# A two-network graph kernel: attribute tiles worked ahead of both attention loops, logits scattered before the gathers, and the third layer's block and norms rearranged

### Which function is being tuned?

```python
N, E = 2500, 40000          # nodes, edges (sorted by dst); D = 256 columns
def gat_conv(x, src, dst, W, a_s, a_d, b, heads, ch):      # with a self loop for each node
    h = (x @ W).reshape(-1, heads, ch)
    al_s = jnp.einsum('nhc,hc->nh', h, a_s)
    al_d = jnp.einsum('nhc,hc->nh', h, a_d)
    e = jax.nn.leaky_relu(al_s[src] + al_d[dst], 0.2)
    m = jax.ops.segment_max(e, dst, num_segments=N)
    ex = jnp.exp(e - m[dst])
    denom = jax.ops.segment_sum(ex, dst, num_segments=N)
    return jax.ops.segment_sum((ex / denom[dst])[:, :, None] * h[src], dst, num_segments=N) + b

h = jnp.maximum(_layernorm(x), 0.0)
h1 = relu(gat_conv(h, ..., W1, heads=4, ch=64))            # layer a
x = x + gat_conv(h1, ..., W2, heads=1, ch=256)             # layer b
h = jnp.maximum(_layernorm(x), 0.0)                        # layer c: the edge network
m1 = (h @ W_node + b_node)[src] * (edge_attr_64 @ W_dist + b_dist)
m2 = edge_attr_128 @ W_edge + b_edge
m = jnp.tanh(jnp.concatenate([m1, m2], axis=1) @ W_comb)
s = jax.ops.segment_sum(m, dst, num_segments=N)
x = x + s / jnp.linalg.norm(s, axis=1, keepdims=True)
```

### Which lines change?

- A class keeps the attribute work. 16 tiles of layer a and 8 of layer b are worked before the loop: in a after the edge weights have been transposed, in b between the node picks. In the loop, step v works tile v+16 (v+8). ScalarE copies these tiles before it takes the exponential of the self loops.
- The edge weights are kept as soon as they are transposed; the self loops' multiplication of the node table is spread over the first 8 steps of the loop.
- The first occurrence of each node is found in three parts beside the node tiles 13 to 15 of the first projection; the logits are scattered ahead of all gathers (before, 6 gathers came first). 44 instead of 40 gathers go before the node maxima in layer a. The zero fills come ahead of the broadcasts.
- The load of x in layer b comes after the first turn of the loop's stores, and its bias is added one tile a turn instead of in the last 8 steps.
- Layer c's projection and loop share one block, and its first 8 loads of products come before the projection. In its last 19 steps GpSimd makes the one-hots, and the norms are taken for 5 node tiles at a time, three groups' reductions inside the steps.

```diff
@@ constants
-ROLLED = 19
+ROLLED = 17
+AHEAD_A, AHEAD_B = 2, 1
-FIRST_GATHERS = 6
-NOW_A, NOW_B = 40, 46
+NOW_A, NOW_B = 44, 46
@@ prepare_edges: beside(dve, v)
+        elif 13 <= v < 16:
+            find_starts(dve, v - 13)
...
+        if part == 0:
+            dve.wait_ge(rows_in, 16 * NT)
+            link(dve.tensor_tensor(cmp, bcast(node_f, [[1, NT], [0, TE]]), rows, ALU.subtract))
+        elif part == 1:
+            link(dve.tensor_scalar(cmp, cmp, 0.0, 1.0, ALU.max, ALU.min))
+        elif part == 2:
+            link(dve.tensor_reduce(count, cmp, AX_X, ALU.add))
...
@@ edge_weights, scalar
         for n in range(HALVES // 2, HALVES):
             store_halves(act, n)
+        attributes.copy_ahead(act)
         act.wait_ge(self_ready, 1)
         act.activation(self_x, self_e, ACT.Exp).then_inc(self_done, 1)
@@ edge_weights, tensor
+                if i % 2 and NT - i < 2 * TURN * attributes.ahead:
+                    attributes.work_ahead(k, pe, TURN * attributes.ahead - (NT - i) // 2 - 1)
...
                 last.then_inc(ex_turned, 1)
+            for u in range(TURN * attributes.ahead):
+                attributes.work_ahead(k, pe, u)
@@ edge_weights, vector
         if by_tile:
+            keep_weights(dve)
             dve.wait_ge(max_in, 16 * NT)
...
-        for h in range(H):
-            loop = table[:, :, h * (D // H + 1):(h + 1) * (D // H + 1)]
-            dve.tensor_tensor(loop, loop, bcast(self_x[:, :, h], [[H, NT], [0, D // H + 1]]), ALU.mult)
...
+    def self_loop(dve, i):
+        loop = table[:, i, :].rearrange("p (h c) -> p h c", h=H)
+        dve.tensor_tensor(loop, loop, bcast(self_x[:, i, :], [[1, H], [0, D // H + 1]]), ALU.mult)
@@ Attributes
+    def work_ahead(self, k, pe, u):
+        if u == 0:
+            self.turn(k, pe, 0, 0, 0)
+        if u + 1 < TURN * self.ahead:
+            self.turn(k, pe, u + 1, (u + 1) % TURN, (u + 1) // TURN)
+        self.products(k, pe, u, u % TURN)
...
+    def copy_ahead(self, act):
+        n = TURN * self.ahead
+        self.copy_turned(act, 0, 0)
+        for u in range(n):
+            if u + 1 < n:
+                self.copy_turned(act, u + 1, (u + 1) % TURN)
+            self.copy_parts(act, u, u % TURN, u // TURN)
@@ sum_messages, tensor
-                if still(v, tiles):
-                    turn(v, s, it)
+                u = v + TURN * ahead
+                if still(u, tiles):
+                    attributes.turn(k, pe, u, s, it + ahead)
@@ sum_messages, vector
+                if isinstance(v, int) and v < TURN:
+                    for i in range(s * NT // TURN, (s + 1) * NT // TURN):
+                        self_loop(dve, i)
...
-                if first_tile > 0 and isinstance(v, int) and v >= STEPS - TURN:
-                    for i in range(s * NT // TURN, (s + 1) * NT // TURN):
-                        dve.wait_ge(x_in, 16)
-                        dve.tensor_tensor(k.x[:, i, :], k.x[:, i, :], k.b2[:, :], ALU.add)
+                if first_tile > 0 and s == TURN - 1 and (not isinstance(it, int) or 0 < it <= NT):
+                    dve.wait_ge(x_in, 16)
+                    x_tile = k.x[:, bass.ds(it - 1, 1), :].rearrange("p a c -> p (a c)")
+                    dve.tensor_tensor(x_tile, x_tile, k.b2[:, :], ALU.add)
@@ attention_layer, gpsimd
             if inputs:
-                pool.wait_ge(stored, all_stored)
-                pool.wait_ge(k.tile_src_ready, 1)
-                for v in range(FIRST_GATHERS):
-                    rows.gather(k, pool, table_dram, v)
                 pool.wait_ge(k.start_ready, 1)
                 pool.wait_ge(k.zero_out, 64)
@@ edge_network
+        def place_late(pool, v):
+            at_least(pool, summed, v + 1 - MSGS)
+            for n in range(2):
+                last = pool.tensor_scalar(onehot[:, v % MSGS, n, :], k.iota_n[0:TE, :], step_dst[:, v, n:n + 1], None,
+                                          ALU.is_equal)
+            last.then_inc(late_onehot, 1)
...
-            for i in range(0, NT, FEW):
-                act.wait_ge(added, STEPS)
-                act.activation(square[:, i:i + FEW, :], acc[:, i:i + FEW, :], ACT.Square).then_inc(square_ready, 1)
-            act.wait_ge(squared, 1)
-            act.activation(norm, norm, ACT.Sqrt).then_inc(rooted, 1)
+            for g in range(FEWS):
+                few = slice(FEW * g, FEW * (g + 1))
+                act.wait_ge(added, final_after(g) + 1)
+                act.activation(square[:, few, :], acc[:, few, :], ACT.Square).then_inc(square_ready, 1)
+                act.wait_ge(squared, g + 1)
+                act.activation(norm[:, few], norm[:, few], ACT.Sqrt).then_inc(rooted, 1)
...
+                    for g in range(FEWS):
+                        if isinstance(v, int) and v == final_after(g) + 4:
+                            reduce(g)
+                        if isinstance(v, int) and v == final_after(g) + 7:
+                            finish(g)
```

More of the change, by code:

```diff
@@ L625, in compare_scalar, with find_starts, compare_rest @@
         act.activation(part.bitcast(FP8), away, ACT.Relu, bias=1.0, scale=-1.0, saturate=False).then_inc(k.hot_rest, 1)
-    def find_starts(dve):
+    def find_starts(dve, part):
         link = links[0]
[L630 to L640, removed]
+        if part == 0:
[5 more added lines that the diff above has]
+            link(dve.tensor_reduce(count, cmp, AX_X, ALU.add))
+            link(dve.tensor_copy(whole_i, count))
+            dve.tensor_tensor(has, count, whole_i, ALU.is_equal)
+            link(dve.scalar_tensor_tensor(start, node_tile_f, float(TE), whole_i, ALU.mult, ALU.add))
+            dve.scalar_tensor_tensor(k.start_at[:, :], has, float(SKIP), start, ALU.mult, ALU.add).then_inc(k.start_ready, 1)
+    def compare_rest(dve):
+        for i in range(EARLY_HALVES, 2 * EARLY_SHARES):
+            compare(dve, i)
+    return rest_tensor, beside, compare_scalar, compare_rest
 def at_least(eng, sem, value):
@@ L1103, in edge_weights @@
         ps_rows = [k.bank[i][:, 0:4 * P].rearrange("p (i n) -> p i n", i=4) for i in range(5)]
-        ps_node = [k.bank[4 + i][:, 0:EC] for i in range(PICKS)]
+        ps_node = [k.bank[2 + i][:, 0:EC] for i in range(NODE_PICKS)]
     own, own_d = full[:, 0:H, :], full[:, H:W, :]
@@ L1145, in _, with load_ahead @@
             sp.dma_start(max_rows_dram.rearrange("(p j) h -> p j h", j=EC), max_rows).then_inc(max_out, 16)
+        def load_ahead():
+            sp.wait_ge(rows_read, groups)
+            for g in range(2):
+                attributes.load(k, sp, g, g)
+        if not by_tile:
+            load_ahead()
         sp.wait_ge(ex_ready, 1)
@@ L1152, in _ @@
             sp.dma_start(ex_v, ex_rows.rearrange("(p c) h q -> p c h q", c=KEYS)).then_inc(ex_in, 16)
-        sp.wait_ge(rows_read, groups)
-        for g in range(2):
-            attributes.load(k, sp, g, g)
+            load_ahead()
     @block.gpsimd
@@ L1162, in _ @@
         pool.wait_ge(stored, all_stored)
-        already = FIRST_GATHERS if find_starts else 0
-        for v in range(already, gathered):
-            if v == already + 4:
+        if compare_rest:
+            pool.wait_ge(k.tile_src_ready, 1)
+        for v in range(gathered):
+            if v == 4:
                 pool.wait_ge(alpha_out, 16)
-                if find_starts:
+                if compare_rest:
                     pool.wait_ge(k.tables_ready, 1)
@@ L1214, in _ @@
             share = g * G // SHARE
[L1215 removed]
+            if compare_rest and g * G % SHARE == 0:
                 if share < EARLY_SHARES:
@@ L1258, in _, with keep_weights @@
             last.then_inc(ex_turned, 1)
+    def keep_weights(dve):
+        for h in range(H):
+            dve.wait_ge(ex_turned, h + 1)
+            if by_tile:
+                last = dve.tensor_copy(step_ex[:, :, h], ex_ps[h].rearrange("p r c -> p (r c)"))
+            else:
+                last = dve.tensor_copy(step_ex, ex_ps[h].rearrange("p c v n -> p (c v n)"))
+        last.then_inc(k.ex_used, 1)
     def mark_rows(dve, link):
@@ L1365, in _ @@
             fold[1](dve)
+        attributes.set_ones(dve)
         if by_tile:
+            keep_weights(dve)
             dve.wait_ge(max_in, 16 * NT)
@@ new lines, in edge_weights, with __init__ @@
+    return self_loop
+class Attributes:
+    def __init__(self, k, name, first_tile, ahead):
+        self.first_tile, self.ahead = first_tile, ahead
+        bytes_of_x = (NT - 1) * D - ATTRS
+        if first_tile == 0:
+            room = k.x[0:TE, 0:NT - 1, :].rearrange("p i c -> p (i c)")[:, bytes_of_x:]
+            products = Room(k.work[:, :])
+        else:
+            room = k.hot[0:TE, 0:4 * ATTRS].bitcast(FP32)
+            products = Room(k.hot[:, 4 * ATTRS:8 * ATTRS].bitcast(FP32))
+        self.sb = room.rearrange("p (g n t c) -> p g n t c", g=2, n=2, t=GROUP)
+        self.turned_sb = products.take(DE, [2, 2, P])
+        self.parts = products.take(P, [2, PAIR, D + HID])
+        self.used = products.at
```

(127 more changed lines are left out.)

104 lines of the change are left out of this document (44 added, 60 removed).

### What did one profiled run look like?

The page is one execution under the profiler, slowest core; times in us unless marked ns, Lnnn a source line. Parts: engine busy times, 40 slices in busy tenths (PEclk is TensorE's granted clock), DMA queues, the critical chain, the costliest instruction groups (busy, mean ns, idle before and its releaser), DMA issues. The chain is left out here.

```text
span 1549.1 us, 31175 instructions
## 1 busy us (share of the span) xinstructions
PE 1228.0 (79%) x7734; PEld 955.2 (62%) x7735; DVE 954.3 (62%) x2286; ACT 502.9 (32%) x1111; POOL 1012.8 (65%) x1049
## 2 busy tenths in 40 slices
PE   2592199998888986759899998985688888888884
PEld 2492077776666775647777777763466666666663
DVE  8899466665555654574444444458466666666667
ACT  1790033333333322013333333312333333333331
POOL 5277776777777617775777777720577777777740
PEclk9796589999999997679999999997899999999997
DMA  7624378887777814467888788830677677777632
GB/s 203 200 69 142 85 206 239 248 254 232 222 221 221 232 58 101 107 197 212 239 239 237 231 242 237 240 99 7 193 205 205 204 205 205 206 207 202 205 118 67
DMA packets 242854, 288.20 MB, mean 186 GB/s; under 512 B 77322, under 2 KB 216183, under 8 KB 242047
## 3 DMA queue, kind: packets, MB, share of 16 engines
q1 hardware_dynamic: 186873, 176.99, 37.3%
q0 software_dynamic: 43008, 105.58, 25.7%
q10 hardware_dynamic: 12906, 4.81, 1.4%
HBM read 212.98 MB, written 74.63 MB: 186 GB/s over the span
## 5 line engine op out<-in xcount | busy, mean ns | idle before, releaser
L1573 PE MATMUL bank<-ring,work 128*128 x1408 | 386.7, 400 | 44.1 <-issue 28.4
L1792 POOL DMA_INDIRECT ring<-node_dram,tile_src x314 | 299.5, 954 | 170.6 <-issue 164.2
L258 POOL DMA_INDIRECT ring<-atable_dram,tile_src x314 | 311.5, 992 | 125.0 <-issue 89.3
L258 POOL DMA_INDIRECT ring<-btable_dram,tile_src x314 | 304.2, 969 | 108.7 <-issue 85.4
L1573 PEld LDWEIGHTS bank<-ring,work 128*128 128x128 f32 x1408 | 244.0, 192 | 108.8 <-issue 83.5
L1509 ACT ACTIVATE work<-bank 128x384 f32<-128x384 f32 x313 | 153.8, 491 | 435.7 <-PE bank L1552 430.5
L1596 DVE TENSOR_TENSOR nodes<-bank,nodes 128x260 f32 (+1 forms) x352 | 149.5, 425 | 230.7 <-PE bank L1573 228.2
L1856 PE MATMUL bank<-ring,work 128*128 x704 | 193.5, 401 | 41.6 <-ACT ring L1808 41.6
L1856 PEld LDWEIGHTS bank<-ring,work 128*128 128x128 f32 x704 | 120.6, 189 | 114.6 <-issue 104.6
L1551 PE MATMUL bank<-w_edge_comb,work 128*128 128x256 f32 x626 | 188.6, 382 | 0.0
L1895 DVE TENSOR_TENSOR work<-bank,ring 128x512 f32<-128x512 f32 x157 | 108.6, 692 | 123.6 <-PE bank L1845 109.5
(11 more groups left out here) (253 smaller groups left out, 1490.3 us busy)
## 6 DMA issues: line engine op xcount, KB each, us to landing
ring<-parts_dram SPq DMA_DIRECT2D x157, 384.0 KB, 3.6
parts_dram<-work SPq DMA_DIRECT2D x156, 384.0 KB
x_nodes<-in_edge_attr_dram SPq DMA_DIRECT2D x40, 256.0 KB
hot<-in_edge_attr_dram SPq DMA_DIRECT2D x38, 256.0 KB
x_nodes<-in_edge_attr_dram SPq DMA_DIRECT2D x40, 128.0 KB
ring<-atable_dram,tile_src POOLq DMA_INDIRECT x314, 3.6
ring<-btable_dram,tile_src POOLq DMA_INDIRECT x314, 3.9
ring<-node_dram,tile_src POOLq DMA_INDIRECT x314
```

What stands on the lines that cost most here:

```text
L258: pool.indirect_dma_start(self.ring[:, t % (2 * RING), :], None, table_dram, bass.IndirectOffsetOnAxis(ap=k.tile_src[:, t:t + 1], axis=0)) ...
L1573: last = pe.matmul(ps[b], onehot[:, s % MSGS, n, :], pair[:, n * cols:(n + 1) * cols], start=n == 0, stop=n == 1)
L1792: pool.indirect_dma_start(node[:, q % HELD, n, :], None, table_dram, bass.IndirectOffsetOnAxis(ap=k.tile_src[:, t:t + 1], axis=0)).then_in ...
```

### What were the times without the change?

| | |
|---|---|
| time, median of 3 runs | 1549.22 us (1547.3 to 1549.3) |
| the profiled execution: its time, its span | 1550.8 us, 1549.1 us |
| TensorE busy | 1228.0 us (79%) |
| VectorE busy | 954.3 us (62%) |
| ScalarE busy | 502.9 us (32%) |
| GpSimd busy | 1012.8 us (65%) |
| granted TensorE clock, mean | 0.925 of full speed |

### What did the forecast say?

TensorE and GpSimd's gathers bind loops a and b at nearly the same pace, a projection-and-stores chain layer c's start, unoverlapped norms the end. Sum: 2 - 10 - 4 - 10 = -22 us, so 1527 us; range 1511 to 1545.

### Did it help?

Faster: a run takes 1.3% less time than it did.

The changed kernel takes 1528.85 us (median of 4 runs, 1528.35 to 1530.97) against 1549.26 us for the kernel before (4 runs): a ratio of 0.9873, 95% interval 0.9856 to 0.989, so 20 us faster. The profiled execution spans 1529.2 us against 1549.1.

The account below looks back on a forecast made before the run.

Parts of the forecast that it names:

- The forecast's 7 us for layer b's tiles: Layer b's loop, bound by TensorE: 8 tiles worked ahead at 0.85 us each, 7 us less.
- The 5 us for the bias: Layer b's last steps, where VectorE was the slower engine: about 5 us less from the bias additions leaving them.
- The 2 us of longer preamble: Before layer b's loop: the longer preamble takes 2 us back, leaving layer b a net gain of 10 us.
- Layer a, forecast 2 us slower: Layer a: loop starts a few us later, 14 us of TensorE time given back, but gathers bind; net 2 us slower.
- The search for starts: Layer a, before VectorE's picks: moving it wins only about 2 us; inside the projection it costs about 5.
- Layer c's start, forecast 4 us: Start of layer c: one block and products loaded beforehand, 4 us less.
- The tail: From 1528.9 us to the span's end: 20 us of norms standing alone, about 10 remain, so 10 us less.
- the one-hots on GpSimd should keep up with about 0.9 us a step: Layer c's last steps: GpSimd making the one-hots keeps pace at about 0.9 us a step.

Follow-up runs that it names:

- a second pair of runs: Changed kernel without layer b's tiles ahead, load of x before the loop's stores: 1536.46 us; the same with the bias in the last 8 steps too: 1539.66 us.

### Why was the prediction right?

**The outcome.** The kernel went from 1549.26 to 1528.85 us; 1527 was forecast. The main cause is layer b: its loop, from the first scatter (the matmuls that add gathered rows to nodes) to the last addition, went from 376.0 to 361.2 us. Eight attribute tiles were worked before that loop, between node picks (products that TensorE makes and VectorE reads) during which TensorE otherwise waits for VectorE, and the loop is TensorE's. With those 8 tiles put back into the loop, and the load of x kept ahead of it, the loop took 369.4 us and the kernel 1536.5 us: 8.2 us of loop, 1.0 us a tile, the difference of a step with a tile (2.16 us) and one without (1.11 us) in the trace. A second part is the addition of layer b's bias, which left the last 8 steps: the end of the loop, from the 161st addition on, took 20.9 us before and 16.9 after, and 20.9 again when the bias was put back. The whole loop was 2.1 us longer in that run, and 2.3 us in a second pair of runs; the rest is chance differences elsewhere in the loop, 1.4 us of them in steps 32 to 47, where the changed kernel's granted clock was 0.96 and the other's 1.00. With tiles and bias both put back the loop took 371.7 us, so 4.3 us of the 14.8 were won by neither. Of these, 2.7 lie in steps 128 to 151, where two more turns of 8 steps are written out instead of looped over: the 16 steps there took 33.1 us against 35.0. That is read from the traces; no run undid it alone. The other 1.6 us are within what two traces differ by: layer a's loop, with equal code, took 364.8 to 367.1 us in six of them. The self loops spread over the first steps and the products' buffer in another place were not tried alone.

**The forecast's 7 us for layer b's tiles** was right, with a size of step that came from layer a: it counted 0.85 us a tile (1.96 less 1.11), layer b's was 1.05, since its steps with tiles take 2.16 us. **The 5 us for the bias** were 4.0 at the end of the loop, and 2.1 and 2.3 over whole loops. **The written-out turns** were not in the forecast. **The 2 us of longer preamble**, the stretch before layer b's loop, didn't appear: the picks ended 5.7 us later (678.2 against 672.5), and the multiplication of the whole table by the self loops' weights (5.6 us) was gone from the path. The picks took 22.1 us instead of 17.4, and still 21.6 with no tiles ahead, so the tiles themselves cost them 0.5 us. The other 4.2 came with the node picks' banks, two now instead of four, with VectorE waiting 0.4 to 0.5 us for TensorE between them; that the banks are the reason is argued, not shown. The first scatter came at 683.0 against 683.1 us. In all 14.8 instead of 10.

**Layer a, forecast 2 us slower,** came out even: its last scatter started at 567.4 against 567.1 us. That the gathers bind was right. The loop started 5.9 us later, TensorE had 16 tiles less to do in it, and the time wasn't gained, because GpSimd's gathers carry that loop: it found the ring of gathered rows full, waited 19.7 us instead of 9.0, and issued its last gather at 543.6 instead of 537.1 us. The time from the last gather to the last scatter was shorter by the same 6 us. With no tiles ahead in layer a the first scatter came at 185.2 us, GpSimd waited 4.9 us, the last gather was issued at 528.2 us, the last scatter started 11 us earlier and the kernel took 1522.9 us. So here the tiles worked ahead lose 6 us by the medians (the intervals of the two ratios, 0.9806 to 0.9868 and 0.9856 to 0.989, overlap a little, and the traces put it at 10 us), and they hid what the other parts (logits first, weights kept early, self loops spread) win in layer a. The forecast set 20 to 25 us of tiles against 20 us in which TensorE idled, so that the loop would start a few us later. That it did is luck: the tiles delayed it by 17.8 us (185.2 to 203.0), so little of them was hidden, and the other parts, which the forecast gave nothing here, had brought it forward by 11.9 (197.1 to 185.2). The forecast expected the loop to gain nothing from the tiles, and didn't see that it would be better off without them.

**The search for starts.** The search for each node's first edge stood in front of the picks. That moving it away would win almost nothing was read rightly from a wait of 1.86 us: VectorE stood before the logits' table anyway. The projection grew by 6.9 us (5 were forecast), but the picks began at 76.0 as before, since the store of the logits landed in 5.8 us (68.2 to 74.0) instead of 12.5 (61.3 to 73.8). This was not foreseen.

**Layer c's start, forecast 4 us, gave 2.8**: the shared block and the products loaded before. That was not isolated. Its loop lost 1.2 again.

**The tail is the term that was mis-sized: 10 us forecast, 3.3 measured.** The part after the last addition shrank from 20.2 to 11.5 us, nearly as forecast. But "the one-hots on GpSimd should keep up with about 0.9 us a step" was wrong: GpSimd took 0.60 us for each half, 1.2 us a step, and the last 20 scatters took 23.9 us instead of 18.5. With the norms taken out of those steps again and the one-hots left on GpSimd they still took 21.7 us. So 3.2 us of the loss are GpSimd's pace, and the other 2.2 are VectorE, whose five normalisations in a row (2.7 us) hold up the additions. Norms taken early therefore won 6.5 us (8.7 behind the last addition less 2.2 before it), and the one-hots on GpSimd lost 3.2; early norms with the one-hots left on VectorE were not tried. The GPSIMD Engine Reference of the Trainium skill, section 4.1, calls elementwise work with one input on GpSimd "roughly line-rate". At this size the traces show GpSimd slower: 0.60 us for a comparison of 128x128 float32, against 0.34 us for comparison and multiplication of the same size on VectorE in layer b, and 0.42 us for both halves in one VectorE instruction in layer c. One size can't tell a lower rate from a fixed cost of each instruction.

The sum came within 2 us because the errors cancelled: layer b 4.8 us more than forecast, layer a 2 better, the tail 6.7 less, layer c's start and loop 2.4 less. The direction and the main term were read rightly; that the total fits so closely is luck.

**What both kernels leave.** At the end of layer b's attribute work TensorE stands about 5 us in either kernel for the load of the last tile, which SyncE issues only once the tiles before it are turned (here the kernel before; 4.76 us in the changed one):

```profile
1024.18 0.69 PE L1542 MATMUL bank<-ident,hot 128*128 128x128 f32 x2 [5.12 <-DMA hot<-in_edge_attr_dram]
```

### What carries over to other kernels?

In this kernel work moved ahead of a loop won 8 us where TensorE bound the loop and TensorE had been waiting in the stretch the work moved into. The same move lost 6 in the loop that GpSimd's gathers carry, where it delayed the consumer and filled the ring. So ask of both: which engine binds the loop, and what does the loop's start wait for? Before giving an engine "idle" work in a tight stretch, take its own duration for that instruction from a trace, and check the issue point of any transfer that now stands behind a loop's first turn: here it was harmless only as long as that turn was done ahead. Compare two traces turn by turn before a difference of whole loops is called the price of an edit: here 1.4 us of 2.1 came from one stretch at a lower granted clock.

### What did the runs show of the hardware?

- An elementwise comparison of 128x128 float32 took 0.60 us on GpSimd (34 instructions, 594 to 712 ns) and came at 1.16 us for two.
- Putting one load of 2.5 MB between the loop's product stores, at 705 us instead of ahead of the loop, made ScalarE wait 9.4 us in one piece for a store, and the loop 7.1 us longer.
- At the start of the turn from step 136 of layer b TensorE stood 1.29 us where the turn was a pass of a loop, and 0.75 us where it was written out.
- The store of the logits took 12.5 us to land in one kernel and 5.8 us in the other, with the same shape and the same engine issuing it; why was not isolated.
